# Layer-1 WKV attention: the key-value product moved from VectorE to GpSimd, the two scans swapped, and the last barrier left out

## What was changed

Three edits: the product exp(K)*V runs on GpSimd and not on VectorE; in `emit_scan` the A scan (with the copies around it) stands before the B scan; and the barrier at the end of the last layernorm is left out, so each output store waits only for the last write of its own chunk.

```diff
-    def layernorm(self, tag):
+    def layernorm(self, tag, last=False):
...
-        em.barrier()
+        if not last:
+            em.barrier()
         es.close()
...
-            ekv = em.op("vector", lambda e, a=ekv_b, x_=ekb, y_=vv: e.tensor_tensor(
+            ekv = em.op("gpsimd", lambda e, a=ekv_b, x_=ekb, y_=vv: e.tensor_tensor(
                 a.ap[:], x_.ap[:], y_.ap[:], ALU.mult),
                 after=ekb.rdeps() + vv.rdeps() + ekv_b.wdeps())
...
+            ca = em.op("vector", lambda e, c=cc, a=ab: e.tensor_copy(
+                a.ap[:, 0:1], CAB.ap[:, c:c + 1]),
+                after=CAB.rdeps() + ab.wdeps())
+            CAB.read(ca); ab.wrote(ca)
+            sa = em.op("vector", lambda e, c=cc, a=ab, x_=ekv_b: e.tensor_tensor_scan(
+                a.ap[:, 1:513], DCOL.ap[:, c:c + 1].to_broadcast([128, 512]),
+                x_.ap[:], CAB.ap[:, c:c + 1], ALU.mult, ALU.add),
+                after=[ca] + ekv_b.rdeps() + DCOL.rdeps() + CAB.rdeps() + ab.wdeps())
+            DCOL.read(sa); CAB.read(sa); ekv_b.read(sa); ab.wrote(sa)
+            ua = em.op("vector", lambda e, c=cc, a=ab: e.tensor_copy(
+                CAB.ap[:, c:c + 1], a.ap[:, 512:513]),
+                after=[sa] + CAB.wdeps())
+            ab.read(ua); CAB.wrote(ua)
             cb = em.op("vector", lambda e, c=cc, a=bb: e.tensor_copy(
...
             bb.read(ub); CBB.wrote(ub)
-            ca = em.op("vector", lambda e, c=cc, a=ab: e.tensor_copy(
...
-            ab.read(ua); CAB.wrote(ua)
...
-            b.layernorm("ln3")
+            b.layernorm("ln3", last=("a0" in blocks))
```

## The program it belongs to

```python
# --- layer 0 ---
x = _layernorm(x + _L0_attn_ref(x, ...))
x = _layernorm(x + _L0_ffn_ref(x, ...))
# --- layer 1 ---
x = _layernorm(x + _L1_attn_ref(x, ...))
x = _layernorm(x + _L1_ffn_ref(x, ...))

def _L1_attn_ref(x, ...):
    xx = jnp.pad(x, ((0, 0), (1, 0), (0, 0)))[:, :-1]
    xk = x * time_mix_k + xx * (1.0 - time_mix_k)     # the same for xv, xr
    k = xk @ Wk.T; v = xv @ Wv.T; sr = sigmoid(xr @ Wr.T)
    w = -jnp.exp(time_decay)
    # per channel, over time (the max p only guards the exponentials):
    #   y_t = (A + e^(u+k_t) v_t) / (B + e^(u+k_t))
    #   A   = e^w A + e^(k_t) v_t ;  B = e^w B + e^(k_t)
    rwkv = sr * _wkv(w, time_first, k, v)
    return rwkv @ Wo.T
```

## Where the time went without the edit

| | |
|---|---|
| time, median of 2 runs | 3676.7 us (3653.21 to 3700.18) |
| the profiled execution, its own time | 3656.26 us |
| its span, slowest core (core 4) | 3654.7 us |
| spans of the 8 cores | 3604.1 to 3654.7 us |
| busy in the span: TensorE, VectorE, ScalarE, GpSimd | 63%, 34%, 26%, 15% |
| WKV scans, about 2170 to 2635 us: VectorE busy | 44% to 68% in stretches of 100 us |
| granted TensorE clock, mean of the core | 0.758 |

### Profiler output for the unedited kernel

How to read it: one execution, slowest core, us unless ns; L and a number is a source line. 1 busy time by engine, 2 the same in 40 slices (tenths; PEclk the granted TensorE clock), 3 DMA queues, 4 the chain that set the end, 5 groups by cost and what they waited for, 6 DMA issues and landing times.

```text
span 3654.7 us, 28628 instructions; the slowest of 8 cores (3604.1 to 3654.7 us)
## 1 busy us (share of the span) xinstructions
PE 2303.8 (63%) x7902; PEld 841.1 (23%) x7902; DVE 1245.5 (34%) x1945; ACT 944.3 (26%) x1370; POOL 539.7 (15%) x552
## 2 busy tenths in 40 slices
PE   5666766676665377768694235536434869697841
PEld 2222222222222032323231012212101324242310
DVE  2333333333335631000103786464364310101145
ACT  0245644464441111101021113334221101020111
POOL 0000000000001500000001654141133000000024
PEclk9877777777777588889897567768756888786965
DMA  4000000000000076989894061001103688889822
GB/s 123 13 6 3 5 7 6 4 4 7 1 12 12 0 127 115 161 147 167 147 161 81 0 111 31 29 25 39 34 10 58 110 142 151 140 146 152 154 53 92
DMA packets 47027, 254.52 MB, mean 70 GB/s; under 512 B 4519, under 2 KB 13032, under 8 KB 19358
## 3 DMA queue, kind: packets, MB, share of 16 engines
q0 software_dynamic: 31104, 218.15, 34.9%
q1 hardware_dynamic: 15726, 34.44, 2.9%
q10 hardware_dynamic: 48, 0.10, 0.0%
HBM read 462.37 MB, written 12.60 MB: 130 GB/s over the span
## 4 chain that ended last, share of the span: by engine, by line
PE 43%; DVE 20%; DMA 16%; ACT 8%; issue 7%; POOL 3%; DVEq 1%; ACTq 0%; POOLq 0%; SPq 0%
PE P L800 11%; PE P L823 7%; DMA W1B<-W1g 5%; PE P L472 4%; PE P L500 4%; PE P L440 4%; PE P L841 4%; DMA W2B<-W2g 4%; ACT PBt L481 4%; DMA X2B<-W2g 3%; PE P L1118 2%; DMA X1B<-W1g 2%; PE P L1030 2%; PE P L576 2%; PE P L374 2%
## 5 line engine op out<-in xcount | busy, mean ns | idle before, releaser
L481 ACT ACTIVATE PBt<-P,BSP 128x512 bf16<-128x512 f32 x640 | 407.0, 691 | 409.6 <-PE P L472 405.7
L808 ACT ACTIVATE HB<-P,CP 128x512 bf16<-128x512 f32 x256 | 175.8, 687 | 1026.2 <-PE P L800 1013.3
L500 PE MATMUL P<-PBt,VT 128*65 128x512 bf16 x640 | 315.4, 496 | 93.7 <-DVE PBt L489 77.6
L472 PE MATMUL P<-QA,KA 67*128 67x512 bf16 x640 | 304.5, 510 | 8.1 <-DVE KA L449 8.0
L800 PE MATMUL P<-XB,X1B 128*128 128x512 bf16 x1024 | 282.0, 427 | 27.3 <-DMA X1B<-W1g 26.7
L800 PE MATMUL P<-XB,W1B 128*128 128x512 bf16 x1024 | 256.5, 397 | 42.5 <-DMA W1B<-W1g 42.1
L489 DVE TENSOR_TENSOR PBt<-PBt,M 128x512 bf16<-128x512 bf16 x256 | 108.8, 425 | 331.5 <-ACT PBt L481 330.5
L764 DVE SCALAR_TENSOR_TENSOR F0T<-P,CP,GBF 128x512 f32<-128x512 f32 x32 | 23.9, 747 | 539.3 <-PE P L823 329.3
L1208 DVE SCALAR_TENSOR_TENSOR F1T<-P,CP,XR 128x512 f32<-128x512 f32 x32 | 23.9, 747 | 534.0 <-PE P L823 341.2
L1030 PE MATMUL P<-XB,KTA 128*128 128x512 bf16 x256 | 88.3, 502 | 184.7 <-ACT EKb L1037 130.4
L841 PE MATMUL P<-HB,X2B 128*128 128x512 bf16 x384 | 135.8, 524 | 100.8 <-DMA X2B<-W2g 91.6
(11 more groups left out here) (259 smaller groups left out, 2986.3 us busy)
## 6 DMA issues: line engine op xcount, KB each, us to landing
W2B<-W2g POOLq DMA_DIRECT2D x64, 1024.0 KB, 10.3
X2B<-W2g POOLq DMA_DIRECT2D x64, 1024.0 KB, 9.9
W1B<-W1g POOLq DMA_DIRECT2D x32, 1024.0 KB, 13.4
X1B<-W1g POOLq DMA_DIRECT2D x32, 1024.0 KB, 10.4
XR<-xT SPq DMA_DIRECT2D x8, 1024.0 KB
RTA<-rt_bf SPq DMA_DIRECT2D x32, 256.0 KB
OTB<-ot_bf SPq DMA_DIRECT2D x8, 1024.0 KB
yT<-XR SPq DMA_DIRECT2D x8, 1024.0 KB
```

The lines of the kernel that those rows point to most:

```text
L472: kb=ka, qb=qa: e.matmul(P.ap[:], kb.ap[0:67, k * 128:(k + 1) * 128], qb.ap[0:67, q:q + 512], start=True, stop=True),
L481: tex = em.op("scalar", lambda e, P=psc, b=pb, bc=bcol: e.activation(b.ap[:], P.ap[:], AF.Exp, scale=0.125, bias=BSP.ap[:, bc:bc + 1]), af ...
L500: f=first, l=last: e.matmul(P.ap[0:65, :], VT.ap[:, (k * H + hh) * 65:(k * H + hh) * 65 + 65], b.ap[:], start=f, stop=l),
L808: ev = em.op("scalar", lambda e, P=Ph, h=hc: e.activation(HBc[h].ap, P.ap[:], act, bias=self.CP.ap[:, b1_off + h:b1_off + h + 1], scale=1. ...
```

## A guess before measuring

It took the WKV stage as bound by a serial loop over three engines, VectorE idling at exp(K)*V. Terms -90 + 12 - 14 = -92 us from 3676.7, set to 3575 us because the profiled 3656 seemed more usual; range 3530 to 3630.

## On the chip

Change in run time: -3.2%.

| | before | after |
|---|---|---|
| median of all runs | 3666.25 us (3633.48 to 3742.21, 10 runs) | 3529.77 us (3521.1 to 3605.77, 11 runs) |
| ratio, undisturbed runs alone | 1 | 0.9682, 95% interval 0.9661 to 0.9703 |
| the profiled execution, its span | 3656.26 us, 3654.7 us | 3529.77 us, 3528.2 us |

The ratio leaves out runs in which the cores of one die ran at a lower clock; it is the number to go by. On some 3640 us it makes 116 us less, where I had forecast 92.

The account below looks back on a forecast made before the run.

Parts of the forecast that it names:

- The loop and its period: WKV stage: scan group (about 5 us) hidden, ScalarE plus GpSimd multiply left; period from 11.2 to about 7.4 us, perhaps 8.
- The count: WKV stage: the wait stood in 26 of 32 chunks; 26 x 3.5, about 90 us off.
- The block heads: Head of each block: product queues behind GpSimd's mixes, A scan needs it first; 4 us in three blocks, 12 us back.
- The scan order: WKV scans: putting A before B is neutral, apart from the A scan needing the product first at block heads.
- The stores: End of kernel: without the barrier most output stores pass under the last multiplies; 14 us off.
- The rival, VectorE and GpSimd slowing each other: WKV stage: SBUF contention doubles multiply times, 32 chunks lose 2 to 3 us each, about 3740 us; slower by over 2%: 0.04.

## Review

### Why the prediction was right, and which terms were off

The main cause of the measured gain: VectorE works through its instructions in program order, and the product exp(K)*V of the next chunk stood ahead of the scan of the present one. That product could not start until the next V was evicted, the eviction waited (through a shared buffer) for the GpSimd multiply of the chunk before, and so a scan whose inputs were long ready stood behind it. The wait was 139 us in 26 places. With the product off VectorE's queue the WKV stage fell from 523.0 to 423.2 us. With the product left on VectorE and only issued later, directly ahead of the scan that reads it, the stage took 419.9 us and the kernel 0.9711 of the time before (0.9678 to 0.9744). With the product on GpSimd and VectorE made to wait for it as before, the stage took 529.9 us, although VectorE's work there had fallen by 23.7 us. The place in the order is the cause; the move to another engine is only one way to change the place. What the engine itself is worth shows with the B scan first in both cases: 415.8 us with the product on GpSimd, 419.9 us with it late on VectorE.

By the Trainium skill's page "PSUM — Partial Sum Buffer", section "Engine vs sequencer instructions", the queues of ScalarE, VectorE and GpSimd are strict FIFO. These traces agree: VectorE stood 139.0 us at the product placed early, with ready scans behind it, and 18.9 us at the product placed late.

Point by point:

- **The loop and its period: right.** I had said that the scan group would be hidden behind ScalarE and the GpSimd multiply, and taken the new period as the old one less ScalarE's own wait, 11.2 - 3.83, about 7.4 us, perhaps nearer 8. It is 7.67. The 0.3 us above 7.4 are mostly ScalarE's wait ahead of the sigmoid, 0.46 us where it was 0.20, for the GpSimd multiply by the sigmoid, which now takes 1.42 and not 1.15 us.
- **The count: mis-sized.** I took 26 waits at 3.5 us each, 90 us. The 21 ordinary intervals from one exp(-ln) on ScalarE to the next gave 3.5 us each, 73 us together, and the three that hold an output projection gave 9.3 us each, 27.9 us where 3.5 each would be 10.5. There the product had also held back VectorE's adds to the stream, and TensorE stood 41.4 us, in three places, with both PSUM banks full; now it stands 0.9 us. With the product on GpSimd and only the scans still made to wait for it, so that the adds alone were free, these three fell from 102.4 to 84.1 us. I had not followed that second queue of work behind the same blocked instruction.
- **The block heads: mis-sized, 12 us given back against 0.2 us measured.** I charged 4 us in three blocks for the product queueing behind GpSimd's mixes with the A scan first. The intervals over the three heads went 41.1 to 41.9, 41.0 to 41.9 and 13.9 to 12.4 us. The A scan did wait there, 2.38, 2.38 and 5.53 us, but little of it came through to the end of the interval: with the product late on VectorE, where no GpSimd queue stands before the scan, the same intervals took 41.4, 41.5 and 10.4 us, 2.9 us less in all.
- **The scan order: not quite neutral, as I had called it, but a small loss.** With the B scan back in front the stage took 415.8 us, 7.4 less; that order gains at the end of each block, where the last interval is 2.2 us and not 5.1.
- **The stores: right, 14 us forecast and 12.3 us measured.** The tail, from the start of the last multiply-add to the end of the span, fell from 23.9 to 11.6 us. With the barrier left out alone the kernel took 0.9967 of the time before, with a tail of 11.6 us. What is left is the last chunk's own way: it is final 1.3 us into the tail, and its store has to be issued and to land.
- **The rival, VectorE and GpSimd slowing each other: it happens, but costs little of the 2 to 3 us per chunk that I had named.** VectorE's numerator multiply went from 0.74 to 1.63 us, its denominator multiply from 0.75 to 1.46 us and the product on GpSimd takes 1.71 us where it takes 1.26 us undisturbed. So VectorE is busy 10.6 us longer than before with 32 instructions fewer. But the loop is closed by ScalarE and the GpSimd multiply, and ScalarE finds the denominator ready 1.4 us early (done at 2329.10, its table load at 2330.53), so VectorE's longer multiplies cost nothing there. What does come through is the GpSimd multiply by the sigmoid, stretched from 1.15 to 1.42 us in the loop: most of the 0.3 us of each period, some 5 us in 21 intervals.

I had taken 92 us off; by stage it was -99.8 - 12.3 + 0.4 = -111.7 us. What the blocked product held back was some 101 us and not 90, the block heads cost 0.2 us and not 12, and the stores gave 12.3 us and not 14. The two sources are independent: the barrier alone gave 0.9967 and the order alone 0.9711, and 0.9967 x 0.9711 = 0.9679, against 0.9682 for the whole change.

That the time met the range was close to luck. The median of all runs after, 3529.77 us, is only by rounding the low edge of the range 3530 to 3630, and six of the eleven runs lie below it. The point of 3575 us is 45 us too high. Its starting point was not off: 3575 + 92 = 3667, and the median before was 3666.25. Some 20 us are the mis-sized terms. The other 25 come from the spread of the runs (3633 to 3742 before, 3521 to 3606 after): the two medians lie 136.5 us apart, where the ratio makes 116.

### What to carry to other kernels

Where an engine is half idle and its longest wait stands on a small instruction, ask what stands behind that instruction in the queue and whether its inputs are ready: moving the waiter behind the ready work can be worth nearly all that moving it to another engine is (here the kernel took 0.9711 of its time with no work moved). Count every kind of work behind the blocked instruction, and follow each to the engine that waits for it: here the scans freed ScalarE and the adds freed TensorE. An engine's busy time is no measure of the gain; in this stage it rose while the time fell by a fifth. A barrier ahead of the output stores costs the overlap of the stores with the last arithmetic, 12 us for 8 MB here.

### What the runs showed of the hardware that was not expected

When a VectorE instruction with two SBUF inputs and a GpSimd multiply meet, the one that starts second is stretched. The spans look as if it waited for the first to end: the GpSimd product that starts at 2328.51 ends at 2330.22, which is about its own 1.26 us after VectorE's multiply ends at 2329.10 (2330.36). The Trainium skill's page "SBUF — State Buffer", section "SBUF: two separate sides", says that of two such instructions the one that starts later is blocked for the whole of the other; these spans agree to about 0.2 us.

The durations after (core 0; in ns, min, median and max):

```profile
L1042 POOL TENSOR_TENSOR EKVb<-EKb,VVb x32: 1256/1706/1720, 2181.1 to 2534.5; 128x512 f32<-128x512 f32 x32
L1057 DVE TENSOR_TENSOR_SCAN Ab<-DCOL,CAB,EKVb x32: 1284/1286/2199, 2182.6 to 2536.3; 128x512 f32<-128x512 f32 x32
L1079 DVE SCALAR_TENSOR_TENSOR NUMb<-EKVb,EUCOL,Ab x32: 740/1627/1645, 2186.7 to 2539.5; 128x512 f32<-128x512 f32 x32
L1084 DVE SCALAR_TENSOR_TENSOR EKVb<-EKb,EUCOL,Bb x32: 750/1458/1465, 2187.5 to 2541.3; 128x512 f32<-128x512 f32 x32
```

The scans obey the same pattern, although their median of 1.286 us looks untouched: few of them start while a GpSimd multiply runs. Three A scans did, 0.14 to 0.21 us behind the start of a product of 1.26 us, and took 2.14 to 2.20 us. Where the scan started first it kept its 1.285 us, and a GpSimd multiply that started with 0.26 to 0.59 us of the scan left took 1.31 to 1.64 us instead of 1.26. With the B scan put back ahead of the A scan, the steady loop shows both (core 0):

```profile
2328.52 1.16 POOL L1099 TENSOR_TENSOR RWK<-NUMb,SRBb 128x512 bf16<-128x512 f32 x1
...
2329.17 1.59 DVE L1057 TENSOR_TENSOR_SCAN Bb<-DCOL,CBB,EKb 128x512 f32<-128x512 f32 x1 [1.85 <-ACT EKb L1038]
...
2329.76 2.06 POOL L1042 TENSOR_TENSOR EKVb<-EKb,VVb 128x512 f32<-128x512 f32 x1
```

The scan starts with 0.51 us of the first GpSimd multiply left and takes 0.30 us more than its 1.28; the product starts with 1.00 us of the scan left and takes 0.80 us more than its 1.26. In the pairs of this loop the extra time is what was left of the other instruction, less some 0.20 us between a scan and a GpSimd multiply, and less 0.13 to 0.20 us between two multiplies. VectorE's adds to the stream, which read one input from SBUF and one from PSUM, are not stretched: seven on core 0 of the kernel after started while a GpSimd multiply ran, and kept their 0.69 us.

TensorE's granted clock in the stretch rose from 0.75 to 0.80, with the waits between its groups of matmuls shorter. The eight K matmuls of one chunk of the steady loop, before (core 4) and after (core 0):

```profile
2364.49 3.57 PE L1030 MATMUL P<-XB,KTA 128*128 128x512 bf16 x8 [5.86 <-ACT EKb L1037]
```

```profile
2327.82 1.89 PE L1031 MATMUL P<-XB,KTA 128*128 128x512 bf16 x8 [0.70 <-ACT EKb L1038]
```

The two times are close to the ratio of 2 between the clock's two levels, 1.2 and 2.4 GHz. In the ordinary intervals TensorE is off the path that closes the loop. In the three with the output projection it is on it, and there no run separates the clock's share from the wait that went.
